# Starting addresses of SBUF buffers in a spectral convolution followed by a 3x3 convolution: padding and another order of declarations

### What is the reference?

```python
def layer0(u):                      # u = group norm of x, 32 groups of 2 channels
    u_ft = jnp.fft.rfft2(u, axes=(1, 2))
    top = einsum('bxyi,ioxy->bxyo', u_ft[:, :32, :32, :], w_pos)     # complex, (64, 64, 32, 32)
    bot = einsum('bxyi,ioxy->bxyo', u_ft[:, 224:, :32, :], w_neg)
    out_ft = zeros; out_ft[:, :32, :32] = top; out_ft[:, 224:, :32] = bot
    return jnp.fft.irfft2(out_ft, s=(256, 256), axes=(1, 2))

x = x + layer0(gn(x))
x = x + conv3x3(gn(x), kernels)     # 64 -> 64 channels, stride 1, pad 1
```

### What was edited?

A buffer of 56 fp32 (224 bytes per partition) that nobody uses is put before `room`. In phase A three small buffers move behind the large ones, and in phase B the small and oddly sized ones (`yb` with rows of 258 elements, `sc`, `seed`) move to the end. No instruction and no size of a used buffer is altered. By the label of the change, every large buffer that transfers touch then begins at a multiple of 512 bytes.

```diff
@@ program
         fi_hi = sb("fi_hi", [P, W], F32R)
         fi_lo = sb("fi_lo", [P, W], F32R)
+        sb("to_512", [P, 56])
         setup(nc, cst_in, ker, ps, cst, con, ones, halves, taps, w_sq, fi_hi, fi_lo)
@@ phase_a
         sq = sb("a_sq", [P, 3, RC * 2 * C])
         acc = sb("a_acc", [P, RC * 2 * C])
-        red = sb("a_red", [P, NDS + 1, C // GRP])
-        tot = sb("a_tot", [P, C // GRP])
-        red4 = sb("a_red4", [P, 2, C // GRP, GRP])
         gw = sb("a_gw", [P, C, P])
         gh = sb("a_gh", [P, C, P])
         xh = sb("a_xh", [P, NKY, C])
         xc = sb("a_xc", [P, NKX, NKY])
+        red = sb("a_red", [P, NDS + 1, C // GRP])
+        tot = sb("a_tot", [P, C // GRP])
+        red4 = sb("a_red4", [P, 2, C // GRP, GRP])
@@ phase_b
-        sc = sb("b_sc", [P, 56])
         th = sb("b_th", [P, H, C], F32R)
-        yb = sb("b_yb", [P, 2, 2, ZW])
+        xt = sb("b_xt", [P, XU, 2, RC, C])
+        ob = sb("b_ob", [P, OB, RB, 2 * C])
         vb = sb("b_vb", [P, 4, 2, NP, PH])
-        xt = sb("b_xt", [P, XU, 2, RC, C])
         zh = sb("b_zh", [P, RING, NP, PH], F16)
         zl = sb("b_zl", [P, RING, NP, PH], F16)
         wh = [sb(f"b_wh{i}", [P, NP, 4, C], F16) for i in range(2)]
         wl = [sb(f"b_wl{i}", [P, NP, 4, C], F16) for i in range(2)]
+        m1 = sb("b_m1", [P, RB * C])
         wc = sb("b_wc", [P, 2, C])
-        m1 = sb("b_m1", [P, RB * C])
         diag = sb("b_diag", [P, C])
+        mrow = [sb(f"b_mrow{i}", [P, C]) for i in range(2)]
+        yb = sb("b_yb", [P, 2, 2, ZW])
+        sc = sb("b_sc", [P, 56])
         seed = sb("b_seed", [1, OB, 8])
-        mrow = [sb(f"b_mrow{i}", [P, C]) for i in range(2)]
-        ob = sb("b_ob", [P, OB, RB, 2 * C])
```

### What does the profiler show before the change?

How to read it: one execution, slowest core, us unless ns; L and a number is a source line. 1 busy time by engine, 2 the same in 40 slices (tenths; PEclk the granted TensorE clock), 3 DMA queues, 4 the chain that set the end, 5 groups by cost and what they waited for, 6 DMA issues and landing times.

```text
span 2872.2 us, 78866 instructions
## 1 busy us (share of the span) xinstructions
PE 2576.3 (90%) x32683; PEld 2204.6 (77%) x32683; DVE 2431.6 (85%) x3694; ACT 1651.9 (58%) x2171; POOL 1107.6 (39%) x903
## 2 busy tenths in 40 slices
PE   4899988444449999999999999999999999999999
PEld 1433334244448999999999999999999999999998
DVE  4777767433338999999999999999999999999998
ACT  3666677111135666756666675666667566666654
POOL 2333443111104444444444444444444444444444
PEclk9999999767869999999999999999999999999999
DMA  9999999999956566765766676575657657665664
GB/s 238 290 299 296 295 295 271 259 303 310 302 96 133 139 135 140 156 145 123 169 137 137 138 158 144 123 169 136 138 136 160 142 125 168 136 140 128 139 148 111
DMA packets 1138529, 517.84 MB, mean 180 GB/s; under 512 B 540053, under 2 KB 1129877, under 8 KB 1136149
## 3 DMA queue, kind: packets, MB, share of 16 engines
q1 hardware_dynamic: 1095092, 437.54, 65.3%
q10 hardware_dynamic: 36480, 50.33, 6.5%
q0 software_dynamic: 6624, 25.17, 2.7%
HBM read 361.99 MB, written 150.99 MB: 179 GB/s over the span
## 4 chain that ended last, share of the span: by engine, by line
issue 36%; POOL 26%; PE 8%; DVE 2%; POOLq 0%; DVEq 0%; ACT 0%; ACTq 0%
POOL b_vb L1226 16%; POOL b_m L1234 10%; PE ps L860 6%; PE ps L834 1%; PE ps L828 1%; DVE b_zl L1157 0%; PE ps L808 0%; POOLq L1224 0%; DVE b_vb L1152 0%; DVE b_ob L1176 0%; DVE b_ob L1171 0%; DVE b_th L1141 0%; DVE b_ob L1172 0%; DVE b_vb L1153 0%; DVE b_wl L1116 0%
## 5 line engine op out<-in xcount | busy, mean ns | idle before, releaser
L1226 POOL TENSOR_TENSOR b_vb<-b_yb 128x512 f32<-128x512 f32 x512 | 529.1, 1054 | 1104.7 <-ACT b_yb L968 1104.7
L1157 DVE SCALAR_TENSOR_TENSOR b_zl<-b_vb,b_sc,b_zh 128x1024 f16<-128x1024 f32 x512 | 655.5, 1314 | 23.8 <-ACT b_zh L978 20.5
L860 PE MATMUL ps<-b_wh,b_zh 128*128 128x192 f16 (+2 forms) x6080 | 622.8, 239 | 6.6 <-DVE b_zl L1157 5.8
L860 PE MATMUL ps<-b_wl,b_zh 128*128 128x192 f16 (+2 forms) x6080 | 619.0, 238 | 0.0
L860 PE MATMUL ps<-b_wh,b_zl 128*128 128x192 f16 (+2 forms) x6080 | 619.0, 238 | 0.0
L978 ACT ACTIVATE b_zh<-b_vb,b_sc 128x1024 f16<-128x1024 f32 x512 | 586.7, 1162 | 45.3 <-DVE b_vb L1153 28.2
L968 ACT ACTIVATE b_yb<-ps 128x512 f32<-128x512 f32 x512 | 306.1, 599 | 501.4 <-PE ps L834 495.3
L860 PEld LDWEIGHTS ps<-b_wh,b_zh 128*128 128x128 f16 x6080 | 493.1, 98 | 63.9 <-issue 18.8
L860 PEld LDWEIGHTS ps<-b_wl,b_zh 128*128 128x128 f16 x6080 | 495.5, 98 | 23.4
L860 PEld LDWEIGHTS ps<-b_wh,b_zl 128*128 128x128 f16 x6080 | 495.4, 98 | 23.4
L1176 DVE SCALAR_TENSOR_TENSOR b_ob<-ps,b_sc,b_ob 128x512 f32<-128x512 f32 x512 | 383.1, 748 | 27.0 <-DVE b_ob L1172 0.5
(11 more groups left out here) (150 smaller groups left out, 3083.9 us busy)
## 6 DMA issues: line engine op xcount, KB each, us to landing
room<-x SPq DMA_DIRECT2D x256, 512.0 KB, 7.2
b_xt<-x SPq DMA_DIRECT2D x256, 512.0 KB, 7.4
out<-b_ob SPq DMA_DIRECT2D x256, 512.0 KB
modes_x<-a_xc POOLq DMA_DIRECT2D x8, 1024.0 KB, 7.4
room<-L_conv_w_pos_r SPq DMA_DIRECT2D x2, 4096.0 KB, 33.7
room<-L_conv_w_pos_i ACTq DMA_DIRECT2D x2, 4096.0 KB, 38.5
m_w<-L_conv_w_pos_r SPq DMA_DIRECT2D x2, 4096.0 KB, 37.5
m_w<-L_conv_w_pos_i ACTq DMA_DIRECT2D x2, 4096.0 KB, 42.3
```

Source lines behind the costliest of these rows:

```text
L860: last = nc.tensor.matmul(ps[:, CV + i, (row + q0) * C:(row + q1) * C], z[:, pair % RING, part, :], w[:, part, q0:q1, :].rearrange("p q o ...
L1157: v.scalar_tensor_tensor(z_slot(zl, g), v_slot(g), of("rstd", g // NY), z_slot(zh, g), ALU.mult, ALU.subtract).then_inc(z_lo, 1)
L1226: nc.gpsimd.tensor_tensor(vb[:, g % 4, :, 0:2, :], cols[:, :, :, 0:PH], cols[:, :, :, 1:1 + PH], ALU.subtract)\
```

### What were the times without the change?

| | before |
|---|---|
| median time | 2875.8 us |
| time of the profiled execution | 2873.91 us |
| its span | 2872.2 us |
| PE busy | 2576.3 us (90%) |
| DVE busy | 2431.6 us (85%) |
| ACT busy | 1651.9 us (58%) |
| POOL busy | 1107.6 us (39%) |
| DMA moved | 517.84 MB in 1,138,529 packets, mean 180 GB/s |

### What did the forecast say?

The prediction took phase A as bound by transfers, phase B by PE, and phase M as waiting for weights. 2875.8 - 25 (phase A) - 15 (phase M) - 0 (phase B) gave 2836 us, range 2795 to 2878.

### What happened to the run time?

The kernel now needs 1.8% less time.

The changed kernel takes 2822.47 us (median of 4 runs, 2821.43 to 2823.33) against 2875.43 us: the ratio is 0.9818, with a 95% interval of 0.9806 to 0.9829, or 53 us less. One size was told wrongly ahead of the prediction: `room` holds 16,384 fp32, which is 64 KB per partition and not 128 KB. No number of the prediction was worked out from it.

The account below looks back on a forecast made before the run.

Parts of the forecast that it names:

- Phase A is bound by transfers at a price per packet, and the price depends on the place: Phase A, 30 to about 500 us: 290 GB/s looks like 28 ns per 512-byte packet; alignment may make packets cheaper.
- An extra boundary was named, 512 bytes apart: Ring before phase A: it began 288 bytes past a multiple of 512, so each 512-byte packet lay across an extra boundary.
- Phase A shortens by 25 us, until the engines hold it: Phase A: 25 us gained of about 52 us that PE waited for x; the order of PE work keeps some waits.
- Phase M gives 15 us: Phase M: 15 us gained, where PE waited at least 29 + 16 us for weights.
- Phase B gives 0: Phase B: bound by PE, busy 1794 of 1800 us with DMA at 0.64, so transfer gains there bring 0.
- The way to the other side that the forecast named: Phases A and M stay; new operand places cost phase B 10 us, giving 2886 us; slower by over 0.2%: chance 0.11.
- The sum: Whole kernel: 2875.8 less 25 us for phase A and 15 us for phase M, 2835.8, say 2836 us.

### Why was the prediction right, and where a size was off?

The main cause of the measured 53 us is the price of a packet of the transfers into SBUF. With the buffers at multiples of 256 bytes, 99% of the 512-byte packets of x take 27 ns, where 16% did before and the mean was 32.5 ns. With the padding of 224 bytes alone, in the old order, the kernel took 2820.83 us, the whole gain (2822.47 with all of the change); with the changed places in phase B alone it took 2873.14 us, the time before within the interval.

**Phase A is bound by transfers at a price per packet, and the price depends on the place.** The forecast read this from a rate that stood at 290 GB/s and rose only beside larger packets. It was right: with only the ring of x moved 32 bytes, and all else as in the changed kernel, the rate fell from some 345 to 290 GB/s, the loading of x took 475.2 us again, as before the change, and the kernel 23.3 us more. The matmuls that read the ring took 592 ns each at either place, so the operands of the engines are not the cause. Nor does the price need engines that read the ring while it is written: in the kernel before, the packets of x that started from 20 to 21 us took 31.6 ns in the mean (27.5 after the change), and the first instruction that reads the ring started at 22.0 us.

**An extra boundary was named, 512 bytes apart.** The boundary was right and its distance was not. At 256 bytes past a multiple of 512 the kernel took 2821.0 us, as fast as at a multiple; at 64 past it took 2871.84 us, and at 128 past it 2864.92 us. So, of the places tried, those at a multiple of 256 bytes are cheap and the others are not. The Trainium skill, "DMA: Bandwidth & Descriptors", section "How a descriptor splits into AXI transactions", states for reads that a transaction "must start from a 256B-aligned address". The trace agrees on the multiple, though the SBUF side of these loads is written. An estimate worked out from that section of the Trainium skill: a 512-byte packet that starts elsewhere would need three transactions where one in place needs two, a factor of 1.5. The rate measured went from 290 to 347 GB/s, a factor of 1.20, so the time does not grow in proportion to that count. That the extra piece is what costs is argued from the places that cost and those that do not; no run took the path inside the DMA engine apart, and the places in DRAM were never moved.

**Phase A shortens by 25 us, until the engines hold it.** It shortened by 25.5 us. The forecast took about half of the 52 us that PE waited for x. That the half came out so closely is in part luck: nothing ahead of the result told how much cheaper a packet would become. The part that stayed did so for the reason named, the order of the work on the engines, though more on ACT than on PE: after the change the loads wait some 102 us for slots that the squares on ACT have still to read and 39 us for slots of PE, where before they found every slot free. That is why a 20% higher rate gave 5% of the loading time (475.3 to 449.8 us).

**Phase M gives 15 us.** This is the term that was mis-sized: from the first matmul of phase M to the first transpose of phase B the kernel became 21.3 us shorter (296.7 to 275.4 us). The forecast took it from the waits of PE that name a transfer of weights, 29 and 16 us, and those two only fell to 25.4 and 13.3 us. They are a small part of how loads pace the phase: each of two weight buffers is loaded, multiplied, and only then loaded again, and the landing of the slower half of a load into `m_w` went from 43.0 to 37.2 us. So three rounds, from the first load into `m_w` to the last, took 185.0 us in place of 204.9. With only the ring of x moved 32 bytes the phase stayed at 275.4 us, so its gain is its own and none of phase A's. The weight packets point to the same size: their mean went from 55.6 to 50.1 ns, 10% less, and the 245.3 us from the first matmul of phase M to the last became 224.0, 9% less. The granted clock of 600 to 680 us rose from 0.74 to 0.81, but a matmul of the phase took 288 ns in the median both times.

**Phase B gives 0.** It gave 1.8 us of 2015, a little more than nothing: with `b_xt` at a multiple of 256 bytes it took 2010.6 to 2013.2 us in the profiles of five kernels, and 2014.6 to 2015.5 in those of the three others. Meanwhile its 256-byte packets went from 21.8 to 18.1 ns and its DMA share from 0.64 to 0.56. PE was busy for 1794 of 1800 us at both times. The way to the other side that the forecast named, a loss of some 10 us from new places of the engines' operands in phase B, did not come.

The sum came out at 2836 us and the kernel at 2822.47: besides the 6 us by which phase M was put too low, the hand-over from phase A to phase M (1.9 us) and phase B (1.8 us) were put at nothing, and the profiled executions differ by 51 us where the medians differ by 53.

### What carries over to other kernels?

Begin every buffer that transfers write at a multiple of 256 bytes in SBUF, and look at the address, not at the order of declarations: here the constants and a few small buffers ahead of the ring left it 32 bytes past such a multiple, and 224 unused bytes brought back 53 us. The same should hold for each row of a buffer, but no run here had rows that start elsewhere. It pays only in the stages that transfers pace. Phase A showed this by a DMA share above 1, a rate that stood still at one number and a queue that never waited for a free slot. Phase M showed it otherwise: its loads did wait for free buffers (those on SP's queue 201.7 us in all), but every round held the landing of a load. Size the gain from the durations of the packets and from what will hold the stage next, not from the waits that name a transfer, and read the spread of the packets, not their median: 27, 46 and 18 ns, which 16%, 29% and 54% of the packets took before, are what 99%, 78% and 98% took after.

### What did the runs show of the hardware that was not expected?

- At 32, 64 and 128 bytes past a multiple of 256 the loading of x ran at the same 290 GB/s, although the mean packet took 32.5, 32.5 and 33.4 ns. At these three places, how far past did not matter to the rate of 512-byte packets; that it was past did.
- A misplaced packet does not simply take a fixed time more: durations spread. Of the 256-byte packets in phase B, each of which lay across a multiple of 256 bytes, 54% still took 18 ns, and the mean was 21.8 ns; in place, 98% took 18 ns.
- The price is not there from the first packet. In the five kernels with the ring of x out of place, the packets of x that started from 18 to 19 us, in the second microsecond of the loading, took 27.0 to 27.6 ns in the mean, as in place; those from 20 to 22 us took 32.1 to 32.9 ns, against 27.3 to 28.0 in the three kernels with the ring in place. So the price builds up in the first microseconds of a stream of packets; what builds it up, no run shows.
- The stores of the output, which read SBUF in packets of 512 bytes, showed a small price: with `b_ob` 64 bytes past a multiple of 256 and the loads in place (the padding alone) they took 29.2 ns in the mean in phase B, and 28.2 with both in place (the changed kernel).
